# A table region per expert, lists of 13, 4 and 22 blocks, and 40 transposes of the identity ahead of the last list

### What does this kernel compute?

```python
def layer(x):
    n = layernorm(x)
    q, k, v = n @ Wq.T, n @ Wk.T, n @ Wv.T
    x = x + (softmax(q @ k.T) / sqrt(128)) @ v
    n = layernorm(x)
    p = softmax(n @ w_router + b_router)
    e = argmax(p)                              # one expert per token
    y = relu(n @ w1[e] + b1[e]) @ w2[e] + b2[e]
    return x + y * max(p)
```

### What does the change do?

Each expert gets a region of its own in the table, long enough for all tokens, so a row's place is the region's start plus the tokens counted so far; placing takes 5 steps of VectorE instead of 20. The table is no longer filled with padding rows at the start; when the last counts are known, 128 padding rows are written behind each expert's last row. The lists are 13 blocks after group 4, 4 after group 5 and 22 after group 7. They hold block numbers and experts in one row of SBUF, from which all engines read them. VectorE's work on a block is split in two (copy of the first layer's weights, into a ring of four; bias and output), the second layer's sums use three PSUM banks from block 6 on, and TensorE transposes the identity 40 times between block 16 and the last list.

```diff
-ROUTE_STEPS = 20
-WARM_START, WARM_NORM, WARM_SPLIT = 12, 18, 10
+ROUTE_STEPS = 5
+WARM_START, WARM_NORM, WARM_SPLIT, WARM_WAIT = 12, 18, 10, 40
...
-    STAGES = ((GROUPS - 4, full(GROUPS - 4)), (GROUPS - 2, full(GROUPS - 2) - full(GROUPS - 4)),
-              (GROUPS - 1, BLOCKS - full(GROUPS - 2)))
+    STAGES = ((GROUPS - 4, full(GROUPS - 4)), (GROUPS - 3, full(GROUPS - 3) - full(GROUPS - 4)),
+              (GROUPS - 1, BLOCKS - full(GROUPS - 3)))
+    PADS_ON_SP = 5
...
+    table = nc.dram_tensor("expert_rows", (E * REGION + P, ROW), F32, kind="Internal").ap()
...
-        ps_down = ps_s[1][:, G:G + D]
+        LATE = 6
+        def ps_down(d):
+            return (ps_s[1][:, G:G + D], ps_t[1][:, 0:D], ps_u[:, 0:D])[d % 3 if d >= LATE else 0]
...
+        def pad_region(eng, engine, e):
+            at = nc.values_load_multi_w_load_instructions(
+                base_i[0:1, e:e + 1], engines=[engine], min_val=e * REGION, max_val=e * REGION + B * N,
+                skip_runtime_bounds_check_because="a region's start and a count of tokens")[1][0]
+            eng.dma_start(table[bass.ds(at, P), :], pad_rows[:, :]).then_inc(pads_out, 16)
...
-                sp.dma_start(block_order[lo:hi, :], order_i[0:count, n:n + 1],
-                             allow_slow_non_contiguous=True).then_inc(order_out[n], 16)
-                sp.wait_ge(order_out[n], 16)
-                sp.dma_start(order_row[0:1, lo:hi], block_order[lo:hi, :].rearrange("n c -> c n"),
-                             allow_slow_non_contiguous=True).then_inc(order_in[n], 16)
-                sp.wait_ge(order_in[n], 16)
+                if r == LAST:
+                    sp.wait_ge(base_known, 1)
+                    for e in range(PADS_ON_SP):
+                        pad_region(sp, mybir.EngineType.SP, e)
+                    sp.wait_ge(pads_out, 16 * E)
+                    sp.wait_ge(unused_out, 16)
...
-            for n, (lo, hi) in enumerate(((0, BLOCKS // 2), (BLOCKS // 2, BLOCKS))):
-                pool.dma_start(table_columns[:, lo:hi, :],
-                             pad_rows[:, :].unsqueeze(1).to_broadcast([P, hi - lo, ROW])).then_inc(rows_out[n], 16)
...
+            def place_rows(r):
+                s, at = r % 2, ROUTE_STEPS * r
+                dve.wait_ge(counts_ready, r + 1)
+                wait(dve, route, at)
+                tt(place[:, :, :], counts[:, 0:T, :], base[:, :].unsqueeze(1).to_broadcast([P, T, E]), ALU.add)\
+                    .then_inc(route, 1)
+                dve.wait_ge(route, at + 1)
                 dve.wait_ge(pick, PICK_STEPS * r + 6)
+                tt(place[:, :, :], place[:, :, :], chosen[:, s, :, :], ALU.mult).then_inc(route, 1)
+                tt(base[:, :], base[:, :], counts[:, T, :], ALU.add).then_inc(route, 1)
+                dve.wait_ge(route, at + 2)
+                dve.reduce_sum(place1[:, :], place[:, :, :], axis=AX.X).then_inc(route, 1)
+                dve.wait_ge(route, at + 4)
+                dve.tensor_copy(position[:, s, :], place1[:, :]).then_inc(route, 1)
...
             choose(LAST)
+            output_of(7)
+            weights_of(12)
             probability(LAST)
-            moe(8)
-            place_rows(LAST, 0)
-            place_rows(LAST, 1)
-            order_blocks(1)
-            moe(9)
-            moe(10)
+            place_rows(LAST)
+            tell_base()
+            output_of(8)
+            weights_of(13)
+            output_of(9)
+            weights_of(14)
+            output_of(10)
+            weights_of(15)
+            output_of(11)
+            weights_of(16)
             order_blocks(2)
...
+            x_of(13)
+            relu_of(12)
+            act.wait_ge(base_known, 1)
+            for e in range(PADS_ON_SP, E):
+                pad_region(act, mybir.EngineType.Activation, e)
...
             attend(LAST)
-            count(LAST - 1)
             moe(7)
+            moe(8)
+            moe(9)
             transpose_xn2(LAST)
+            moe(10)
             router(LAST)
-            moe(8)
+            moe(11)
             count(LAST)
-            for a in range(9, BLOCKS + 2):
+            for a in range(12, LAST_LIST):
                 moe(a)
+            up(LAST_LIST - 1)
+            down(LAST_LIST - 2)
+            down(LAST_LIST - 1)
+            pe.wait_ge(counts_ready, GROUPS)
+            keep_warm(WARM_WAIT, ps_m)
+            rows_in(LAST_LIST)
+            rows_in(LAST_LIST + 1)
+            up(LAST_LIST)
+            for a in range(LAST_LIST + 2, BLOCKS):
+                moe(a)
```

More of the change, by code:

```diff
@@ L126, in build_layer @@
         counts = sb("counts", [P, T + 1, E])
[L127 to L135, removed]
+        base = sb("base", [P, E])
         place = sb("place", [P, T, E])
         place1 = sb("place1", [P, T])
+        base_i = sb("base_i", [P, E], I32)
@@ new lines, in build_layer @@
+        region_block = sb("region_block", [P, E])
+        slot = sb("slot", [P, BLOCKS])
+        one_each = sb("one_each", [P, E])
+        base_then = sb("base_then", [P, E])
+        reached = sb("reached", [1, E, whole])
+        ready = sb("ready", [1, E])
+        taken = sb("taken", [1, E])
+        upto = sb("upto", [1, E + 1])
+        first_id = sb("first_id", [1, E])
+        past = sb("past", [1, BLOCKS, E + 1])
+        inside = sb("inside", [1, BLOCKS, E])
+        slot_id = sb("slot_id", [1, BLOCKS, E])
@@ L159, in build_layer @@
+        order_f = sb("order_f", [1, 2, BLOCKS])
+        order = sb("order", [1, 2, BLOCKS], I32)
         block_in = [sb(f"block_in{n}", [P, ROW])[:, :] for n in range(RING)]
         block_T = [sb(f"block_T{n}", [P, P])[:, :] for n in range(2)]
-        block_w1 = [sb(f"block_w1{n}", [P, H + HC])[:, :] for n in range(2)]
+        block_w1 = [sb(f"block_w1{n}", [P, H + HC])[:, :] for n in range(W1_RING)]
         hiddenT = [sb(f"hiddenT{n}", [P, H])[:, :] for n in range(2)]
@@ L227, in build_layer @@
         ordered = sem("ordered")
-        order_out = [sem(f"order_out{n}") for n in range(len(STAGES))]
-        order_in = [sem(f"order_in{n}") for n in range(len(STAGES))]
+        base_known = sem("base_known")
+        pads_out = sem("pads_out")
+        unused_out = sem("unused_out")
         rows_out = [sem(f"rows_out{n}") for n in range(2)]
@@ L266, in build_layer, with last_in_same_bank, stage_of, listed @@
         LN2_STEPS = 2 * T + 1
-        POSITION_STEP = 16
+        POSITION_STEP = 5
         PICK_STEPS = 6
-        CONSTS = 4 + E + T + 1 + 5 + 1 + 5
+        CONSTS = 4 + E + 1 + 1 + 3 + 4 + 4
         ps_in = ps_s[0][:, 0:P]
         ps_up = lambda a: (ps_s[0][:, G:G + H], ps_s[1][:, 0:H])[a % 2]
-        ps_down = ps_s[1][:, G:G + D]
+        LATE = 6
+        def ps_down(d):
+            return (ps_s[1][:, G:G + D], ps_t[1][:, 0:D], ps_u[:, 0:D])[d % 3 if d >= LATE else 0]
+        def last_in_same_bank(d):
+            if d <= LATE:
+                return d - 1
+            return d - 3 if d - 3 >= LATE else None
+        LAST_LIST = FIRST[len(STAGES) - 1]
+        def stage_of(a):
+            return sum(a >= FIRST[n] for n in range(1, len(STAGES)))
         def loaded(eng, a):
             eng.wait_ge(b_in[a % RING], 16 * (a // RING + 1))
-        def expert_of(eng, engine, a):
[L283 to L287, removed]
+        def listed(eng, engine, row, a, top):
+            eng.wait_ge(ordered, stage_of(a) + 1)
+            return nc.values_load_multi_w_load_instructions(
+                order[0:1, row, a:a + 1], engines=[engine], min_val=0, max_val=top,
+                skip_runtime_bounds_check_because="a block of the table or an expert, by the ordering's arithmetic")[1][0]
+        def expert_of(eng, engine, a):
+            return listed(eng, engine, 1, a, E - 1)
+        def pad_region(eng, engine, e):
[3 more added lines that the diff above has]
+            eng.dma_start(table[bass.ds(at, P), :], pad_rows[:, :]).then_inc(pads_out, 16)
         block = ctx.enter_context(nc.Block())
@@ L320, in _ @@
                 load_values(b)
-            for n, (r, count) in enumerate(STAGES):
-                lo, hi = FIRST[n], FIRST[n + 1]
-                sp.wait_ge(ordered, n + 1)
-                sp.dma_start(block_order[lo:hi, :], order_i[0:count, n:n + 1],
-                             allow_slow_non_contiguous=True).then_inc(order_out[n], 16)
-                sp.wait_ge(order_out[n], 16)
-                sp.dma_start(order_row[0:1, lo:hi], block_order[lo:hi, :].rearrange("n c -> c n"),
-                             allow_slow_non_contiguous=True).then_inc(order_in[n], 16)
-                sp.wait_ge(order_in[n], 16)
-                for parity in range(2):
[L332 to L336, removed]
+            for n, (r, _) in enumerate(STAGES):
+                if r == LAST:
[4 more added lines that the diff above has]
+                    sp.wait_ge(unused_out, 16)
+                for parity in range(2):
+                    sp.wait_ge(rows_out[parity], 16 * T * len(range(parity, r + 1, 2)))
```

(236 more changed lines are left out.)

216 lines of the change are left out of this document (44 added, 172 removed).

### What did one profiled run look like?

The page is one execution under the profiler, slowest core; times in us unless marked ns, Lnnn a source line. Parts: engine busy times, 40 slices in busy tenths (PEclk is TensorE's granted clock), DMA queues, the critical chain, the costliest instruction groups (busy, mean ns, idle before and its releaser), DMA issues.

```text
span 253.1 us, 4844 instructions
## 1 busy us (share of the span) xinstructions
PE 227.6 (90%) x1318; PEld 172.7 (68%) x1318; DVE 174.4 (69%) x664; ACT 131.9 (52%) x312; POOL 102.6 (41%) x166
## 2 busy tenths in 40 slices
PE   6989999999999999999999989999746589999950
PEld 5867666777677767767777657678545568888840
DVE  3376553968977877986876895857688667666640
ACT  2337577368358358557644454664403156666620
POOL 3870020120640550451340350173327678767670
PEclk9999999999999999999999999999976589999996
DMA  4999980010200120210020125421002273764100
GB/s 122 293 340 372 336 206 21 0 43 17 91 22 0 44 84 0 85 42 4 21 105 4 62 65 167 109 85 34 22 0 76 74 202 97 195 193 136 35 3 0
DMA packets 18838, 24.08 MB, mean 95 GB/s; under 512 B 4617, under 2 KB 14092, under 8 KB 18812
## 3 DMA queue, kind: packets, MB, share of 16 engines
q1 hardware_dynamic: 14747, 12.22, 17.7%
q0 software_dynamic: 4064, 11.56, 13.0%
HBM read 10.12 MB, written 12.01 MB: 87 GB/s over the span
## 4 chain that ended last, share of the span: by engine, by line
PE 77%; DVE 10%; DMA 4%; issue 2%; ACT 2%; SPq 1%; POOLq 0%; POOL 0%; DVEq 0%; ACTq 0%
PE ps_u L1027 21%; PE ps_s L1007 17%; PE ps_t L1016 10%; PE ps_s L1094 8%; PE ps_s L1086 7%; PE ps_m L1055 3%; PE ps_s L1079 2%; PE ps_m L1037 2%; PE ps_m L989 2%; PE ps_m L1049 1%; DMA block_in<-expert_rows 1%; DVE neg_max L527 1%; PE ps_s L997 1%; PE ps_m L982 1%; DMA wv_sb<-in_L_attn_Wv 1%
## 5 line engine op out<-in xcount | busy, mean ns | idle before, releaser
L1027 PE MATMUL ps_u<-probsT,values 128*128 128x512 f32 x128 | 65.8, 600 | 1.6 <-ACT probsT L864 1.6
L1007 PE MATMUL ps_s<-keysT,qT 128*128 128x512 f32 x192 | 54.2, 419 | 1.2 <-DVE keysT L518 0.6
L864 ACT COPY probsT<-ps_t 128x512 f32<-128x512 f32 x56 | 31.9, 588 | 37.5 <-PE ps_t L1016 37.4
L447 POOL DMA_INDIRECT expert_rows<-pay,position x32 | 32.3, 1008 | 42.6 <-DVE scan L662 34.0
L456 POOL DMA_INDIRECT out<-block_out,block_in x39 | 38.5, 988 | 24.9 <-DVE block_out L739 20.9
L856 ACT ACTIVATE probs<-ps_s,neg_max 128x1024 f32<-128x1024 f32 x32 | 35.8, 1118 | 21.8 <-DVE neg_max L527 21.6
L527 DVE TENSOR_REDUCE neg_max<-ps_s 128x1 f32<-128x1024 f32 x32 | 39.1, 1223 | 9.4 <-PE ps_s L1007 8.0
L1007 PEld LDWEIGHTS ps_s<-keysT,qT 128*128 128x128 f32 x192 | 34.9, 188 | 13.2 <-issue 4.4
L1016 PEld LDWEIGHTS ps_t<-ident,probs 128*128 128x128 f32 x256 | 30.6, 141 | 12.1 <-issue 6.3
L1016 PE MATMUL ps_t<-ident,probs 128*128 128x128 f32 x256 | 37.2, 273 | 0.0
L901 ACT ACTIVATE hiddenT<-ps_s,block_w 128x128 f32<-128x128 f32 x78 | 24.4, 364 | 17.1 <-PE ps_s L1086 17.0
(11 more groups left out here) (131 smaller groups left out, 292.4 us busy)
## 6 DMA issues: line engine op xcount, KB each, us to landing
block_in<-expert_rows SPq DMA_DIRECT2D x39, 130.0 KB, 2.3
expert_rows<-pad_rows POOLq DMA_DIRECT2D x1, 2600.0 KB, 20.2
expert_rows<-pad_rows POOLq DMA_DIRECT2D x1, 2470.0 KB
values<-xn SPq DMA_DIRECT2D x8, 256.0 KB, 2.3
w_sb<-in_L_ffn_w SPq DMA_DIRECT2D x1, 1024.0 KB, 19.5
w_sb<-in_L_ffn_w SPq DMA_DIRECT2D x2, 512.0 KB, 18.2
out<-block_out,block_in POOLq DMA_INDIRECT x39, 2.4
x_all<-in_L_attn_x SPq DMA_DIRECT2D x2, 256.0 KB, 2.9
```

What stands on the lines that cost most here:

```text
L447: pool.indirect_dma_start(out=table[:, :], out_offset=bass.IndirectOffsetOnAxis(ap=position[:, s, j:j + 1], axis=0), in_=pay[:, s, j, :], ...
L864: act.copy(probsT[:, c % 2, :], ps_t[c % 2][:, :]).then_inc(pT_copied[c % 2], 1)
L1007: last = pe.matmul(ps_s[j % 2][:, h * G:(h + 1) * G], qT[:, g % 2, qh, j * P:(j + 1) * P], keysT[:, kh, at:at + G], start=(n == 0), stop=( ...
L1027: pe.matmul(ps_u[:, :], values[:, c, :], probsT[:, c % 2, :], start=(c == 0), stop=(c == KC - 1)).then_inc(mixed, 1)
```

### What were the times without the change?

| what | value |
|---|---|
| median of 3 runs | 255.06 us (255.01 to 255.96) |
| profiled execution, its own time | 254.84 us |
| its span in the trace | 253.1 us |
| TensorE busy | 227.6 us (90%) |
| VectorE busy | 174.4 us (69%) |
| ScalarE busy | 131.9 us (52%) |
| GpSimd busy | 102.6 us (41%) |
| mean granted TensorE clock | 0.964 |
| DMA moved | 24.08 MB |

### Did it help?

Faster: a run takes 1.5% less time than it did.

The changed kernel takes 251.38 us (median of 4 runs, 250.58 to 251.78), the kernel before 255.14 us beside it: ratio 0.9851, 95% interval 0.9813 to 0.9889, or 3.8 us less. The profiled execution took 250.58 us and its span is 248.4 us. Disturbed executions are left out of every ratio, though not of the medians; in the two experiments that take scatters off GpSimd the profiled execution was such a one, so their ratios are what counts and their traces give hints at most.

The account below looks back on a forecast made before the run. Expert blocks bound first by waits, then by TensorE: block 17 starts near 204.2, 22 blocks at 1.40 us plus 1.3 us rest end near 236.3 instead of 243.35, 7 us less; predicted 248.0 us, range 244.5 to 252.5.

Parts of the forecast that it names:

- the third bank: Second layer's PSUM sums: could speed TensorE up, but little more comes of it, as GpSimd issues a scatter every 1.28 us.
- Blocks 12 to 16 keep TensorE until about 197.5, too little idle time to lose the clock, and block 17 near 204.2: Before the last list: TensorE busy until about 197.5, some 2 us left idle after the transposes, block 17 starting near 204.2.
- The last group's places were due near 192.6: VectorE's placing of the last group ends near 192.6; about 8 us more work brings the list `ordered` near 201.
- The first load was to follow the list by 0.6 us: Between last list and block 17: 0.6 us of issue after the list, then a landing of 2.3 to 3.7 us.
- 40 transposes fill 4.4 us: TensorE between block 16 and the last list: 40 transposes at 0.11 us fill 4.4 us, leaving some 2 us idle.
- 22 blocks at 1.40 us: The last list on TensorE: 22 blocks at 1.40 us each and 1.3 us of rest end near 236.3.
- GpSimd's 31 scatters, 1.28 us each, end at 237.5: GpSimd's output queue: a scatter issued every 1.28 us, the 31 left after about 197.8 lasting until 237.5.
- 7 us less: End of the expert blocks on TensorE: near 236.3 instead of 243.35, 7 us less.
- The removed padding lies under a busy TensorE: Filling of the table, now dropped: the 5 MB of padding removed lies under a busy TensorE.
- The slower way: Padding writes and VectorE's outputs delay the list to 210, clock falls, eight blocks take 2.05 us, kernel 259; slower: chance 0.09.

### Why was the prediction right in its time, and which steps were not?

The main cause of the gain: three PSUM banks, used by turns for the sums of the experts' second layer. Before, TensorE could not begin a block's second layer until VectorE had read the one before out of the one bank, and the two took turns at 1.39 us a block; with three banks the second layers follow at 1.28. With the last 22 blocks put back to one bank, the changed kernel took 254.26 us, 0.9974 of the kernel before; with the three banks alone the kernel before took 252.45 us, 0.9917; the change as a whole took 251.38 us, 0.9851. So the banks alone give somewhat over half of the gain, and without them hardly any of it is left; what gives the rest beside them was not tested. The Trainium skill, page "PSUM — Partial Sum Buffer", section "Summary: rules for kernel authors", says to target a different bank when PSUM is read while a matmul runs, and to guard by bank with a semaphore. It gives no time for that; here the guard on a single bank is what makes 1.28 us into 1.39.

What limits the gain, read from the trace: GpSimd. Each finished block's scatter holds it for 0.97 us and 0.30 us of issue, 31 of them stand behind the last group's rows, and from the first of the last 22 blocks (17 to 38) on they run without a gap to the end, so a faster TensorE behind that block would not bring the end forward. What a faster GpSimd would bring is less clear: the last block's rows wait 0.6 us in its queue. With the 22 scatters replaced by plain writes from SyncE (their rows left out of the output), the kernel took 248.07 us, 0.9684 of the kernel before. That is 4.3 us less than with the scatters, but not all of it is shown to be the queue's: what follows the last write until the end, 6.2 us behind a scatter, may have become shorter as well. With half of them replaced the ratio was 0.9781, 1.8 us less than with all, which is within the noise. The Trainium skill, page "DMA: Bandwidth & Descriptors", section "Anatomy of one DMA — SWDGE (gpsimd) path", calls the generation of descriptors a small cost and puts most of about 2 us on the write's receipt. The median of 2.3 us from issue to landing is of that size, and no run here divides it. But a scatter of 128 rows holds GpSimd for 0.97 us, which is not small beside 1.28 us a block, and the measurement decides.

That the time fell into the range is in part luck: the forecast put the start of the last 22 blocks 7 us too early and gave them no speed from the third bank, and the two errors have opposite signs. Point by point; "on the old clock" adds the 1.47 us by which the first product of queries and keys comes earlier in the trace after than in the one before:

- "Blocks 12 to 16 keep TensorE until about 197.5, too little idle time to lose the clock, and block 17 near 204.2": wrong. Block 17, the first of the last list, started at 209.87, 211.3 on the old clock, so 7 us late, and no earlier than in the kernel before (196.50 against 196.15 us from the first product of queries and keys). Three terms were mis-sized. The last group's places were due near 192.6 and were ready at 194.96, 3.8 us late on the old clock: TensorE's program now has three more blocks (9 to 11) ahead of that group's count, and waited 2.31 and 2.54 us for VectorE in the one bank of the early blocks (read from the trace, not tested). The first load was to follow the list by 0.6 us; it followed by 1.9 us, held by the last group's rows still landing, beside the padding writes. And block 16 ended at 205.67, 207.1 on the old clock, not at 197.5: on the way TensorE had waited 1.44 us for ScalarE, which was issuing padding writes, and the granted clock had fallen to 0.67 in 200 to 205, before any gap behind block 16. So the 40 transposes, taken to fill a gap, ended at 210.04 and made block 17 wait 2.27 us for them.
- "40 transposes fill 4.4 us": right in length (4.53 us), but they buy nothing that can be measured. Without them the kernel took 251.06 us, 0.9838 (0.9775 to 0.9900): block 17 then started 2.27 us earlier, and a load 1.90 us late and a granted clock of 0.74 took the lead away.
- "22 blocks at 1.40 us": wrong, 1.23 us on the mean (1.27 from block 19 on; the first two run ahead while the pipeline fills). The forecast named the third bank as something that could speed TensorE up, and gave it no time because GpSimd would stop it. It was the main part of the gain: without it in the last 22 blocks 0.0026 of 0.0149 was left.
- "GpSimd's 31 scatters, 1.28 us each, end at 237.5": the mechanism was right, and they do end last. The start was mis-sized: the scatters of outputs began at 201.25 (202.7 on the old clock) instead of 197.8, and GpSimd rested 1.86 us once; 201.25 + 30 x 1.276 + 1.56 (the rest beyond its usual 0.30) + 0.97 is 242.1, and the last scatter ended at 242.22.
- "7 us less": half of it, 3.8 us. A start 7 us too late and 22 blocks 0.17 us faster each (3.7 us) leave about that much. 1.5% is clear of the noise (0.9813 to 0.9889). Two smaller slips: 243.35 is the end of block 37's second layer, and block 38's ended at 244.77; and 26 steps from 205.65 to 243.35 are 1.45 us each, not 1.42, while the transposes of blocks 13 to 38 stood 1.39 apart.
- "The removed padding lies under a busy TensorE": right. From the first product of queries and keys to a later one of them took 111.10 us before and 111.11 after (125.94 and 124.48 in the two traces), while DMA moved 112 GB/s in 25 to 60 us before and 9 after.
- The slower way, a list delayed to 210 by the padding writes and VectorE's outputs, with a lost clock: the list was ready at 203.55 (205.0 on the old clock), and the clock stood at 1.00 from 205 on. It was block 17 that began as late as feared, at 209.87, and the faster blocks paid for it.

### What carries over to other kernels?

When a pipelined loop holds TensorE "busy" the whole time and yet takes longer than its matmuls, look for two engines that take turns on one PSUM bank: the consumer's read starts as the product ends, and the next product starts as the read ends. When one stage gets faster, compare the next engine's issue interval with the new pace first; an engine that is 40% busy over the span can still be full in the stage that ends last. Before filling a gap with idle work for the clock, ask whether the engine behind the gap is the one that sets the end, and whether the gap will still be there when the work before it runs late.

### What was not expected of the hardware?

Removing TensorE's 40 transposes lowered the granted clock, to 0.74 in 210 to 215 us and 0.92 in 215 to 220, against 1.00 in both with them, and the time did not change, 251.06 against 251.38 us. The kernel's own start varies: the first product of queries and keys began between 13.37 and 15.74 us in the traces of five kernels, so two profiled spans that differ by 2 us show nothing until they are counted from a common event.
